# Who splits the next pair's queries: ScalarE and GpSimd in place of VectorE

## The edit

`place_q` leaves VectorE's list for the loop's pairs. Its high part becomes an activation at the end of ScalarE's slot 6 of even batches, its low part a subtraction at the head of GpSimd's slot 7. The call ahead of the loop (`place_q(0)` in VectorE's list) stays as it was.

```diff
@@ gpsimd
-            def batch(b, par, more_t, more_n):
+            def place_q(pair):
+                pool.wait_ge(qs_hi_ok, pair + 1)
+                pool.tensor_tensor(qs_lo, heads[:, :, bass.ds(pair * 2 * S, 2 * S)], qs_hi.bitcast(F32), ALU.subtract
+                                   ).then_inc(qs_ok, 1)
+
+            def batch(b, par, pair, more_t, more_n):
                 for t in range(NT):
+                    if more_t and par == 0 and t == 7:
+                        place_q(pair + 1)
                     if t < NT - 1:
                         split_p(b, par, t + 1)
...
@@ scalar
+            def place_q(pair):
+
+                if not starts(pair):
+                    act.wait_ge(ot_ok, pair * 2 - 2)
+                act.activation(qs_hi, heads[:, :, bass.ds(pair * 2 * S, 2 * S)], ACT.Copy).then_inc(qs_hi_ok, 1)
...
                     if more_n and t in (7, 11):
                         split_n(b + 1, (t - 7) // 4, True)
+                    if more and par == 0 and t == 6:
+                        place_q(pair + 1)
...
@@ vector
                         take_heads(pair - 1, t - 5, loop_pair[t - 5])
-                    if par == 0 and t == 7 and more:
-                        place_q(pair + 1)
```

More of the change, by code:

```diff
@@ L521, in _ @@
             with pool.Fori(0, PAIRS - 1) as i:
[L522 to L526, removed]
+                batch(i * 2, 0, i, True, True)
+                batch(i * 2 + 1, 1, i, True, True)
+            batch(NB - 2, 0, PAIRS - 1, False, True)
+            batch(NB - 1, 1, PAIRS - 1, False, False)
             pool.wait_ge(n_lo_ok, NB * NG)
```

## What the kernel has to compute

```python
q = (x @ Wq).reshape(b, n, HEADS, DIM_HEAD).transpose(0, 2, 1, 3)     # x: layer-normed
k = (context @ Wk).reshape(b, m, HEADS, DIM_HEAD).transpose(0, 2, 1, 3)
v = (context @ Wv).reshape(b, m, HEADS, DIM_HEAD).transpose(0, 2, 1, 3)
scores = jnp.einsum('bhnd,bhmd->bhnm', q, k) * scale
attn = jax.nn.softmax(scores, axis=-1)
out = jnp.einsum('bhnm,bhmd->bhnd', attn, v)
...
x = x + _L0_xattn_ref(_layernorm(x, axis=-1), ctx_1024, ...)
x = x + _L0_attn_ref(_layernorm(x, axis=-1), ...)
x = x + _L0_ffn_ref(_layernorm(x, axis=-1), ...)
```

## The kernel as it stood

| | |
|---|---|
| time, 3 runs | 918.65 us median (916.0 to 919.55) |
| profiled execution | 922.7 us, its span 921.0 us |
| granted TensorE clock, mean of the span | 0.935 of full speed |
| PE, DVE, ACT, POOL busy | 90%, 68%, 64%, 59% of the span |
| chain that ended last, by engine | PE 72%, DVE 13%, issue 8%, ACT 4%, POOL 2% |
| ACT L594, scores out of PSUM, 128x512 | 597 ns each |
| ACT L606, high part of the probabilities, 128x512 | 632 ns each |
| ACT L610, high part of the folded queries, 128x512 | 595 ns each |
| POOL L466, low part of the probabilities, 128x512 | 1314 ns each |
| DVE L887, low part of the folded queries, 128x512 | 686 ns each |
| DVE L854, subtraction of the maximum, 128x512 | 676 ns each |
| DVE L880 and L882, `place_q`, 128x512 | 427 to 1003 ns and 691 to 2753 ns, medians 911 and 2746 |

### One profiled run, no edit

One profiled execution on the slowest core, in us unless ns is written; L12 is line 12 of the kernel. 1 busy time (PEld: TensorE's weight loads), 2 busy tenths in 40 slices (PEclk: granted clock), 3 DMA queues, 4 the chain that ended last, 5 costly groups with the idle time before them and its releaser, 6 DMA issues.

```text
span 921.0 us, 14307 instructions
## 1 busy us (share of the span) xinstructions
PE 828.4 (90%) x4434; PEld 655.8 (71%) x4434; DVE 629.5 (68%) x1035; ACT 589.5 (64%) x960; POOL 544.9 (59%) x378
## 2 busy tenths in 40 slices
PE   5899899989989998999899989998999786878875
PEld 2668677877777877777787877786778565666663
DVE  5346576777786767677767767776768695676653
ACT  3367477767766865677577857775776664555633
POOL 3267667767785777587758757885775871102100
PEclk9799799999998999999899989998999798998977
DMA  7122313222222223132313230413132210000000
GB/s 236 47 71 73 94 49 98 72 72 66 79 73 70 71 71 96 46 94 71 94 41 108 64 96 26 117 49 94 48 94 95 83 63 1 2 1 11 12 11 14
DMA packets 51230, 61.51 MB, mean 67 GB/s; under 512 B 6896, under 2 KB 37888, under 8 KB 51200
## 3 DMA queue, kind: packets, MB, share of 16 engines
q1 hardware_dynamic: 51200, 61.13, 22.2%
HBM read 60.07 MB, written 1.05 MB: 66 GB/s over the span
## 4 chain that ended last, share of the span: by engine, by line
PE 72%; DVE 13%; issue 8%; ACT 4%; POOL 2%; DMA 0%; DVEq 0%; ACTq 0%; POOLq 0%
PE low L1246 28%; PE high L1276 25%; PE low L1233 3%; PE high L1297 2%; PE high L1364 2%; PE high L1458 1%; DVE prob L854 1%; PE low L1431 1%; PE high L1286 1%; DVE acc_lo L892 1%; PE low L1403 1%; PE low L1262 1%; DVE low L864 1%; ACT prob L599 1%; DVE nmax_a L1054 1%
## 5 line engine op out<-in xcount | busy, mean ns | idle before, releaser
L466 POOL TENSOR_TENSOR pt_lo<-prob,pt_hi 128x512 fp32r<-128x512 f32 (+1 forms) x208 | 273.1, 1314 | 194.6 <-ACT pt_hi L606 194.4
L594 ACT ACTIVATE prob<-low 128x512 f32<-128x512 f32 x192 | 114.6, 597 | 140.2 <-PE low L1246 139.6
L841 DVE TENSOR_TENSOR top<-low,top 128x512 f32<-128x512 f32 (+1 forms) x176 | 120.9, 687 | 115.8 <-ACT prob L594 115.7
L1276 PE MATMUL high<-pt_hi,cn_hi 128*128 128x512 f32 (+1 forms) x416 | 173.5, 417 | 6.9 <-POOL pt_lo L466 4.5
L1276 PE MATMUL high<-pt_hi,cn_lo 128*128 128x512 f32 (+1 forms) x416 | 168.9, 406 | 0.0
L1276 PE MATMUL high<-pt_lo,cn_hi 128*128 128x512 f32 (+1 forms) x416 | 168.8, 406 | 0.0
L606 ACT ACTIVATE pt_hi<-prob 128x512 fp32r<-128x512 f32 (+1 forms) x208 | 131.5, 632 | 17.0 <-PE high L1276 8.0
L854 DVE TENSOR_TENSOR prob<-prob,low 128x512 f32<-128x512 f32 (+1 forms) x208 | 140.6, 676 | 1.7 <-PE low L1262 1.7
L599 ACT ACTIVATE prob<-prob 128x512 f32<-128x512 f32 (+1 forms) x208 | 129.9, 625 | 11.6 <-DVE prob L854 11.5
L1246 PE MATMUL low<-qp_hi,ct_hi 128*128 128x512 f32 (+1 forms) x416 | 132.9, 401 | 3.1 <-DVE qp_lo L887 2.0
L460 POOL TENSOR_TENSOR cn_lo<-raw_n,cn_hi 128x1024 fp32r<-128x1024 f32 x64 | 128.4, 2006 | 9.0 <-ACT cn_hi L588 7.0
(11 more groups left out here) (192 smaller groups left out, 1115.1 us busy)
## 6 DMA issues: line engine op xcount, KB each, us to landing
raw_t<-in_ctx_t SPq DMA_DIRECT2D x48, 512.0 KB, 3.6
raw_n<-in_ctx_nat SPq DMA_DIRECT2D x48, 512.0 KB, 3.8
raw_t<-in_ctx_t SPq DMA_DIRECT2D x16, 65.0 KB, 2.0
raw_n<-in_ctx_nat SPq DMA_DIRECT2D x16, 65.0 KB
xs<-in_x SPq DMA_DIRECT2D x2, 512.0 KB, 4.1
prob<-in_w_gate SPq DMA_DIRECT2D x1, 1024.0 KB, 5.0
prob<-in_w_up SPq DMA_DIRECT2D x1, 1024.0 KB, 6.1
prob<-in_w_down SPq DMA_DIRECT2D x1, 1024.0 KB, 5.4
```

What stands on the lines that cost most here:

```text
L466: pool.tensor_tensor(pt_lo[0:n, at, :], prob[0:n, par, t, :], pt_hi[0:n, at, :].bitcast(F32), ALU.subtract).then_inc(pt_lo_ok, 1)
L594: act.activation(prob[0:n, par, u, :], from_[0:n, :], ACT.Copy).then_inc(raw_ok, 1)
L841: dve.tensor_tensor(top[0:n, :], from_[0:n, :], prob[0:n, par, 0, :] if u == 1 else top[0:n, :], ALU.max).then_inc(bank_free, 1)
L1276: last = pe.matmul(acc_ps[2 * par + k][:, :], c_n[0:n, t, k * P:(k + 1) * P], p_t[0:n, h, :], start=(t == 0 and i == 0), stop=(t == NT - 1 ...
```

## Expected

TensorE was taken to bound the loop of pairs, waiting once a pair for VectorE. Terms -2.7, -3.4 and +1.2 gave -4.9 us a pair, x 7 = -34, tempered to about -31: 888 us, range 880 to 903.

## Timing with the edit

Change in run time: -3.0%.

| | before | after |
|---|---|---|
| time, median of 4 runs each | 917.33 us (915.79 to 919.55) | 890.31 us (885.84 to 893.7) |
| ratio, 95% interval | | 0.9701 (0.9641 to 0.976): faster |
| span of the profiled execution | 921.0 us | 891.8 us |
| mean granted clock | 0.935 | 0.957 |

The same stretch of the last looped pair in the timeline of the changed kernel answers to the earlier trace rows; columns as there. Lines of the kernel have moved: L856 is the running maximum, L1266 the transposes of `top`, L634 and L477 the two halves of `place_q` in their new places.

A forecast was written before the change was run, and what follows sets the result against it.

The forecast's parts named there:

- The wait nearly vanishes (-2.7): Slot 9, once a pair: the maximum taken about 2.8 us earlier, so TensorE's 2.83 us wait shrinks by 2.7 us.
- If the clock drop comes from that wait, it goes too (-3.4): Three windows behind the wait, clock at 0.66, 0.50, 0.70: the 3.4 us of TensorE work lost a pair comes back.
- Something comes back: +1.2: First fold to spreading of the maximum: at full clock one 1.4 us `pv` covers only half the chain, costing 1.2 us.
- Net -4.9 a pair: Sum of -2.7, -3.4 and +1.2 us; x 7 = -34, about -31 as one or two pairs lose less clock.
- a milder miss: The wait goes, but smaller waits left in slots 9 and 10 still cost the clock: about 900 us; no chance given.
- The added work has room: ScalarE's 0.6 us falls where it waits for scores; GpSimd's 1.3 us leaves tile 8's low part done by 623.8, product 625.4.
- The change takes both operations, about 3.65 us, off VectorE: VectorE's slot 7: both `place_q` operations, about 3.65 us, go, letting the maximum be taken about 2.8 us earlier.

## Looking back

### Why the prediction was right

The main cause of the measured outcome: once a pair, in slot 9 of the even batch, TensorE stood idle 2.83 us because VectorE, held up by `place_q`, came late to the running maximum of the last tile, and behind that idle time TensorE's clock fell to half. (Most of the hold-up was a wait of `place_q`'s subtraction for GpSimd, see the last point.) The change takes `place_q` off VectorE. In the profiled executions TensorE's wait for the maximum went from 19.8 to 1.1 us over the run and the mean granted clock rose from 0.935 to 0.957; the time went from 917.33 to 890.31 us (888 forecast, range 880 to 903). Putting unneeded work of 3.64 us on VectorE in that slot brought back the wait (18.6 us in all), the low clock and the time (917.91 us).

Point by point:

- **"The wait nearly vanishes (-2.7)."** Right: 2.83 to 0.19 us in a pair.
- **"If the clock drop comes from that wait, it goes too (-3.4)."** The cause was right: with the kernel before and twelve filler matmuls in place of the idle time, the clock stayed full in all seven pairs and 12.3 us came back, though the maximum was as late as ever. The size was somewhat too large. From the start of the transposes of the maximum to the start of the product of tile 10 the kernel before took 8.71 us (629.76 to 638.47) and the changed one 6.81 (600.65 to 607.46), 1.90 less, where the forecast terms give 3.4 - 1.2 = 2.2. With the 1.2 us of the next point that makes about 3.1 us for the clock. The 3.4 took half the clock to double every time; in the rows the products of 128x512 started 0.43 us apart instead of 0.23, and the pairs of narrow fold matmuls 0.21 instead of 0.11, 1.9 times.
- **"Something comes back: +1.2."** Right: TensorE waits 1.01 us ahead of the spreading of the maximum in each of these pairs; the waits of that line grew from 0.7 to 7.9 us. Counted by starts it costs 1.2: 1.41 us lie between the last product (603.98) and the transposes that follow (605.39), where 0.23 is the usual distance.
- **"Net -4.9 a pair."** Measured 88.47 - 83.99 = 4.48 from pair to pair. The clock still fell in two of the changed kernel's pairs (one such period took 85.56 us), which the forecast held for a milder miss and did not put in the sum.
- **"The added work has room."** Right: GpSimd's subtraction took 1.29 us, ScalarE's copy 0.61, and the low part of tile 8 was ready 1.6 us ahead of its product.
- **"The change takes both operations, about 3.65 us, off VectorE."** This is the step that misread its row, without harm to the sum. Most of the 3.65 us was no work of VectorE but a wait for GpSimd. In the kernel before, the 2.75 us subtraction began at 626.29, 0.36 us after GpSimd had begun its own of 128x1024, and ended 0.55 us after that one had:

```profile
625.93 2.55 POOL L460 TENSOR_TENSOR cn_lo<-raw_n,cn_hi 128x1024 fp32r<-128x1024 f32 x1
```

With GpSimd's subtraction moved one slot later, and nothing else, the same instruction took 0.69 us and the kernel 897.1 us. So the gain was to be had in several ways: with only the 0.9 us high part moved, the kernel took 889.04 us, no different from the full change, because VectorE then came ahead of GpSimd's long subtraction and needed 1.18 us for its own. With only the low part moved it took 893.1 us. The gain did not go with the amount of work moved: the 0.9 us part alone gave as much as both together.

The Trainium skill ("SBUF — State Buffer", section "Who interferes with whom") says that a VectorE instruction with two SBUF inputs contends with a GpSimd instruction that reads SBUF, and that whichever began first keeps the shared port to its end. The traces agree, both ways round: VectorE's subtraction grown to 2.75 us behind GpSimd's, and GpSimd's grown from 2.40 to 2.84 us behind VectorE's. Six reductions of one SBUF operand, put on VectorE beside it, left GpSimd's subtraction at 2.38 us.

The ledger of the two profiled executions does not close exactly. Waits for the maximum fell by 18.7 us and those ahead of its spreading grew by 7.2, a net of 11.5; the clock lost 921.0 x 0.065 = 59.9 us before and 891.8 x 0.043 = 38.3 after, 21.5 less; together 33.0 us against 29.2 of span. Matmuls that at half clock started 1.9 and not 2 times as far apart account for part of that difference; how much was not measured by itself.

### What to carry to other kernels

Ask of a long instruction that stands before a wait whether it works or waits itself: compare its time with the same shape elsewhere (0.69 against 2.75 us here) and look at what the neighbour engine was doing when it began. Then shifting either of the two by a slot can be worth as much as moving the work: moving one GpSimd line gave 21.4 us, where the change gave 27. And price a wait of TensorE with the clock behind it: here taking away 2.8 us of idle time gave about 4.5 us a pair, though 1.2 us of another wait came back.

### What the runs showed of the hardware

- VectorE's copy of 128x512 (the high part) appears to be held up in the same way: it took 0.43 us ahead of the loop with GpSimd not at work and 0.91 us in the loop, where it began 0.62 us before GpSimd's running subtraction ended and ended 0.29 us after it (604.91 and 605.82 against 605.53, in the kernel with GpSimd's long subtraction moved). No run moved that neighbour away.
- A wait of 2.8 us (1.9 in one pair) brought the clock down to half in each of seven pairs, in the kernel before and with VectorE loaded again. Waits of at most 0.3 us followed by one of 1.0 us did so in two of seven pairs of the changed kernel, in none of seven with the high part alone moved, and in none of six with the low part alone moved; in that kernel's first pair, with 0.66 us of another wait between them, it fell. 0.7 to 0.8 us followed by 1.0 us did so in four of seven. Executions of the changed kernel differ by as much as 885.84 us at a mean clock of 0.972 and 893.7 us at 0.957. What decides whether such short waits bring the clock down was left open.
- Busy with useless work through the 2.9 us, TensorE kept a granted clock of 1.00 behind them, where idle time had left 0.50. The Trainium skill ("TensorE: Matmul & The Clock Gate", Part 1) says that a hardware monitor sets the clock by how busy the array has been recently, to one of two levels, 1.2 or 2.4 GHz. The run with filler matmuls agrees.
